# VectorE's order of norm rests and row maximum, and the place of GpSimd's weight part, in a vision tower's attention

**Trace summary.** One profiled execution on the slowest core, in us unless ns is written; L12 is line 12 of the kernel. 1 busy time (PEld: TensorE's weight loads), 2 busy tenths in 40 slices (PEclk: granted clock), 3 DMA queues, 4 the chain that ended last, 5 costly groups with the idle time before them and its releaser, 6 DMA issues. The chain is left out here.

```text
span 2154.4 us, 52647 instructions
## 1 busy us (share of the span) xinstructions
PE 1769.2 (82%) x17731; PEld 1589.9 (74%) x17731; DVE 1592.7 (74%) x3866; ACT 1090.0 (51%) x2208; POOL 1271.9 (59%) x1653
## 2 busy tenths in 40 slices
PE   3789999899899898998998988137699999965875
PEld 3678887778778777877787876137699999965875
DVE  3578998889888888888888874488886555643664
ACT  2256666656666666666665654023355555631322
POOL 4366777778777777777777763301225556543553
PEclk8799999999999999999999985568899999987998
DMA  2435566566656666666666542451122665417341
GB/s 74 120 110 156 156 178 179 171 180 186 182 170 181 182 179 175 181 183 173 180 182 180 166 139 86 140 197 50 49 68 86 240 237 183 153 35 260 63 121 29
DMA packets 155588, 321.04 MB, mean 149 GB/s; under 512 B 40521, under 2 KB 97330, under 8 KB 155340
## 3 DMA queue, kind: packets, MB, share of 16 engines
q1 hardware_dynamic: 122348, 259.97, 40.5%
q0 software_dynamic: 25696, 40.79, 7.2%
q10 hardware_dynamic: 7296, 17.12, 2.3%
HBM read 356.64 MB, written 124.48 MB: 223 GB/s over the span
## 5 line engine op out<-in xcount | busy, mean ns | idle before, releaser
L1059 DVE TENSOR_REDUCE s_row_max<-psum 100x4 f32<-100x800 f32 (+2 forms) x320 | 283.3, 901 | 39.4 <-PE psum L632 31.7
L880 ACT ACTIVATE s_p_k<-psum 100x800 f32<-100x800 f32 (+2 forms) x320 | 240.7, 778 | 109.7 <-PE psum L660 109.7
L1593 POOL DMA_INDIRECT out_rows<-s_c_y,s_c_idx_out x106 | 113.3, 1069 | 290.4 <-DVE s_c_y L1776 267.1
L175 PE MATMUL psum<-s_w_hi,s_n1t_hi 128*100 128x384 f32 (+1 forms) x512 | 171.4, 335 | 95.5 <-DVE s_n1t_lo L1023 95.5
L1274 POOL TENSOR_TENSOR s_rstd<-s_var_eps,s_minus_half 100x2 f32<-100x2 f32 x192 | 138.0, 719 | 186.5 <-DVE s_var_eps L1004 186.4
L175 PE MATMUL psum<-s_wemb_hi,s_x_hi 128*100 128x192 f32 x768 | 206.6, 269 | 37.3 <-DVE s_x_lo L954 34.5
L1309 POOL TENSOR_SCALAR_AFFINE_SELECT s_p_k<-s_p_k 100x400 f32<-100x400 f32 (+2 forms) x320 | 194.1, 616 | 66.9 <-ACT s_p_k L880 65.8
L177 PE MATMUL psum<-s_wemb_hi,s_x_lo 128*100 128x192 f32 x768 | 200.9, 262 | 0.0
L1727 ACT ACTIVATE s_c_act<-psum,s_c_b 128x256 f32<-128x256 f32 x318 | 132.8, 468 | 134.3 <-PE psum L1649 94.1
L176 PE MATMUL psum<-s_wemb_lo,s_x_hi 128*100 128x192 f32 x768 | 200.4, 261 | 0.0
L1665 PE MATMUL psum<-s_c_w,s_c_act_hi 128*128 128x384 f32 x636 | 188.4, 364 | 7.9 <-DVE s_c_y L1776 7.7
(11 more groups left out here) (254 smaller groups left out, 6037.5 us busy)
## 6 DMA issues: line engine op xcount, KB each, us to landing
s_c_w<-w_parts SPq DMA_DIRECT2D x53, 1536.0 KB
s_c_w<-w_parts SPq DMA_DIRECT2D x53, 1152.0 KB
s_x_in<-in_x SPq DMA_DIRECT2D x64, 600.0 KB
s_u_w<-w_parts ACTq DMA_DIRECT2D x19, 1536.0 KB
s_q_stack<-qk_dram SPq DMA_DIRECT2D x384, 75.0 KB, 2.6
s_k_stack<-qk_dram SPq DMA_DIRECT2D x384, 75.0 KB, 2.6
s_c_rows<-sorted_rows SPq DMA_DIRECT2D x53, 452.0 KB
expert_in<-s_packed SPq DMA_DIRECT2D x64, 353.1 KB
```

Of the source, the lines that this page charges most:

```text
L175: eng.matmul(out, a_hi, b_hi, start=first, stop=False)
L880: ins = act.activation(dst.rearrange("p (s a) q -> p a s q", a=2), t_banks[:, :, at0:at0 + (b - a) * n].rearrange("p a (s q) -> p a s q", ...
L1059: ins = dve.tensor_reduce(rmax[at.u % 2][:, t, 0:HEADS].rearrange("p (a s) -> p a s", a=2)[:, :, a:b], s_banks[:, :, at0:at0 + (b - a) * n ...
```

**Old kernel.**

| | before |
|---|---|
| median of three runs | 2154.35 us |
| the profiled execution's own time | 2156.19 us |
| its span | 2154.4 us |
| TensorE (PE) busy | 1769.2 us, 82% |
| VectorE (DVE) busy | 1592.7 us, 74% |
| ScalarE (ACT) busy | 1090.0 us, 51% |
| GpSimd (POOL) busy | 1271.9 us, 59% |
| mean granted TensorE clock | 0.905 |

**Reference program.**

```python
tokens = einsum('bpi,di->bpd', patches, W) + b            # 196 patches of 768 numbers
h = layernorm(concat([cls, tokens]) + pos) * gamma + beta  # first norm (image's own)
x = layernorm(h)                                           # second norm, ahead of attention
q, k, v = split(x @ w_qkv.T)
q, k = q*cos + rotate_half(q)*sin, k*cos + rotate_half(k)*sin
p = softmax(where(causal, q @ k.T / 4, min))
h = h + (p @ v) @ w_proj.T
x = layernorm(h)
common, unique = mix of 4 + 4 experts, picked by argmax(x @ Ws + b), FFN 192 -> 768 -> 192
out = h + common + dropped * unique                        # dropped: rows beyond an expert's capacity
```

**Change tried.** Four edits, all in the attention stage. VectorE: the rest of the norm ahead of attention (`n1_lo`) moves from the head of a step to the end of the step before it, and the statistics of the embedded image (`stats1`) from the end of a step to the head of the next; `normalise` goes ahead of `stats2`, and the last row maximum behind `qk_lo`. GpSimd: the lo half of the weight chunk (`chunk_lo_part`) moves from near the end of a step to the next step, between the mask and `affine`; where it stood, GpSimd waits until VectorE has taken the embedding's second half (`emb_sum[1]`). The list of steps in which rows are sorted out (`turn_of`) keeps its faster pace for two steps more.

```diff
-            turn_of.append(max(ready_step(batch_of(j)) + 1, before + (1 if before < IMAGES else j % 2)))
+            turn_of.append(max(ready_step(batch_of(j)) + 1, before + (1 if before < IMAGES + 2 else j % 2)))
...
                 def step(s):                       # VectorE
                     i = s.image
-                    n1_lo(i(2))
+                    stats1(i(1))
                     row_max(i(4), 1)
                     rope(i(2), 0)
                     rope(i(2), 1)
                     patches_lo(i(0))
                     row_max(i(4), 2)
+                    normalise(i(6))
                     stats2(i(1))
-                    normalise(i(6))
-                    row_max(i(4), 3)
                     att_lo(i(6))
                     qk_lo(i(2), 0)
                     qk_lo(i(2), 1)
+                    row_max(i(4), 3)
                     add_router_bias(i(7))
                     residual(i(6))
                     sum_rows(i(0), 0)
...
                     sum_rows(i(0), 1)
-                    stats1(i(0))
+                    n1_lo(i(1))
...
                     root(i(1), 0, norm1)           # GpSimd
                     causal(i(6), 3)
+                    chunk_lo_part(Step(s.n - 1))
                     affine(i(1))
                     rope_sum(i(2), 0)
                     rope_sum(i(2), 1)
...
                     sort_turn(s.n, 1)
-                    chunk_lo_part(s)
+                    if s.n < IMAGES:
+                        pool.wait_ge(emb_sum[1], s.n + 1)
                     causal(i(5), 2)
```

**Effect.** The kernel now needs 1.6% less time.

The kernel after takes 2121.06 us, the median of four runs (2118.6 to 2124.23), beside 2156.3 us for the kernel before (four runs, the three known ahead of the forecast among them). The ratio is 0.9839, with a 95% interval of 0.9813 to 0.9866: about 35 us less.

The account below looks back on a forecast made before the run. TensorE and VectorE were taken to bound the 18 to 20 us image loop together. About 1.15 us saved and 0.9 us lost per step, over 64 steps, gave -16 us: 2138 us, range 2098 to 2178 us.

Parts of the forecast that it names:

- The 16 us: Whole kernel: about 1.15 us saved in a mean step less 0.9 us lost, over 64 steps, giving -16 us.
- about 74 and 58: TensorE over 64 images: 1.15 us a step saved before the query and key product; 0.9 us lost to rotary sums.
- 0.6 us in a quiet step: TensorE ahead of the query and key product: the norm's rest starts near 720.1 instead of 720.71, gaining about 0.6 us.
- 1.12 us at most in one with routing work: Steps where routing work makes VectorE late: putting the norm's rest ahead of the 1.12 us statistics gains up to 1.12 us.
- 1.15 us in a mean step: Attention loop: saving taken for a mean step, set against 0.9 us lost, over 64 steps.
- TensorE waits about 1.5 us a step for the rest of the norm: Ahead of the query and key product: 95.5 us of waiting in the span, about 1.5 us for each of 64 images.
- some 58 us are given back: Query and key transpose: later rotary sums make TensorE wait up to 1 us, about 0.9 us on average.
- about 0.3 us for the weight part: GpSimd chain: the 1.01 us part only partly fits a 0.67 us gap; statistics end 1.0 us later, rotary sums 1.3.
- The moves of normalise and the row maximum: VectorE: normalise before the second norm and the last row maximum later avoid waits for GpSimd's later chain; no work removed.

**Why the forecast had the direction and not the cause.**

The main cause of the measured 35 us is that GpSimd's weight part no longer runs beside VectorE's routing work. Before the change, it and the mask behind it (1.01 and 0.55 us) held a routing operation of 0.19 us to 1.7 us in every second step of the steady part, TensorE then waited about 2.3 us for the rest of the norm ahead of attention, and its granted clock fell to 0.84 to 0.92 in 16 of 21 of the steps behind. With GpSimd's edits alone the kernel took 2087.85 us, 69 us less than before; with only a wait added that keeps the weight part, at its old place, behind VectorE's embedding sum, it took 2098.43 us, 58 us less. VectorE's new order gave nothing: alone it took 2160.35 us beside 2156.77 us, and on top of GpSimd's edits it cost 33 us, of which 27 us came back when norm rest and statistics alone were exchanged back.

So the forecast had the direction by luck: it took its whole gain from VectorE's order, and counted the move that gained, that of the weight part, as a cost. The 16 us are luck as well. TensorE's idle time fell by 16.6 us over the span, but as 42.0 us less for the rest of the norm and 25.4 us more for the rotary sums, where the forecast had about 74 and 58; and the 20.9 us of busy time that went while the mean granted clock rose from 0.905 to 0.921 have no term in it. Its own terms do not give the 16 us either. It put the saving at 0.6 us in a quiet step and 1.12 us at most in one with routing work, but summed with 1.15 us in a mean step; 1.12 us would give 14 us faster at the best, and 0.6 us alone 19 us slower.

Point by point, with a forecast of 2138 us (-16 us) against 2121 us ("quiet" is a step in which no VectorE operation is held up):

- *TensorE and VectorE bound the step together, and TensorE waits about 1.5 us a step for the rest of the norm.* The wait held; that norm, called the first in the forecast, is the second by the reference, the one ahead of attention. But the 1.5 us is a mean of two kinds of step, about 0.93 and about 2.3 us, and the forecast had no cause for the second but "routing work, in which VectorE is late". The trace of before had it: a 100x32 operation of 1.71 us that ends 0.06 us after GpSimd's mask. That missing term is the step of the forecast that failed. It was worth 1.53 us in the held step (19.74 against 18.21 us) and 1.72 us in the step behind it at the lower clock (19.93 us).
- *With the rest first, a quiet step gains about 0.6 us.* It gained 0.10 us: TensorE's wait went from 0.93 to 0.83 us. The estimate let ScalarE's rounded half follow the transpose within half a microsecond. The timeline of ScalarE before the change shows that the third norm stands ahead of it:

```profile
718.54 0.99 ACT L811 ACTIVATE s_packed<-s_packed,s_shift,s_rstd 100x192 f32<-100x192 f32 x2
719.43 0.76 ACT L833 ACTIVATE s_packed<-s_packed,s_shift,s_rstd 100x64 f32<-100x64 f32 x2
720.10 0.47 ACT L842 CAST s_n1t_hi<-psum 96x400 fp32r<-96x400 f32 x1
```

  The half ends at 720.57, and VectorE's rest began at 720.71 in the old order already: there was 0.14 us to win, not 0.6.
- *A step with routing work gains up to 1.12 us by the order.* Those steps did come down, with TensorE's wait from 2.36 to 0.83 us, but the time came with the removed hold. With VectorE's order alone, routing operations of 1.72 us stayed; TensorE's wait for the rest of the norm fell from 95.5 to 76.3 us over the span, the wait for the rotary sums grew from 8.1 to 22.8 us, and the mean step was 19.56 us beside 19.47 us.
- *The statistics come about 1 us later, and the chain over GpSimd, with the weight part in it, makes TensorE wait at the query and key transpose; some 58 us are given back.* The mechanism was right and the size too large: the wait there is 0.36 us, 33.5 us over the span beside 8.1 us before. The steady step is 18.75 us where a quiet step of before took 18.21 us; the part of that which the two waits do not give was not traced. The forecast counted the wait from a TensorE that came 0.6 us earlier, which it did not. It also charged about 0.3 us for the weight part: with GpSimd's edits alone, the part stands in the same chain and most steps take 18.2 to 18.4 us, so that it fits into the slack that was there.
- *The moves of normalise and the row maximum keep VectorE from waiting for the later chain.* Shown for the two together: with the weight part moved and norm rest and statistics exchanged, but without these two moves, the kernel took 2153.91 us, and TensorE waited 40.0 us over the span for VectorE's attention output, 0.3 us with them.

The Trainium skill bears on the hold: the page "SBUF — State Buffer", section "SBUF: two separate sides", says that VectorE and GpSimd share a pair of ports as an exclusive lock: of a VectorE operation with two SBUF inputs and a GpSimd operation that reads SBUF, the one that starts first has the pair for its whole instruction, and the other fully blocks. The trace agrees that the VectorE operation, which has two such inputs, was blocked: 1.71 us in place of 0.19 us. It differs in the rest: in the kernel before, this operation is recorded as starting at 737.23 us, 0.15 us ahead of the weight part, and it waited through two GpSimd instructions. That the lock is what held the operation is this page's account; the runs show that the hold goes when GpSimd waits.

What stays open: the 10 us between GpSimd's edits alone and the added wait alone (in the latter some steps still reach 20 us); the pace of the sorting steps, which was never run by itself; and what decides on the granted clock. Five of the 21 waits of about 2.3 us before the change were followed by a quiet step at the full clock, and with the exchange on GpSimd's edits steps with much the same waits ran at 1.00 and at 0.92.

**What to carry to other kernels.**

Look for the same instruction at two durations: a tiny operation that takes almost nine times its usual time, and ends with another engine's instruction, names the neighbour to move or to hold back, and one wait on the engine with slack can be worth more than an order on the busy one. Before moving an operation ahead on its engine, read when its last input really comes: the producer's own queue may already set that time. Where a change has several parts, time them apart, since here one part gained 69 us and the other lost 33 us of it.

**What the runs showed of the hardware.**

- A VectorE operation of 0.19 us that started beside GpSimd's issue of an indirect DMA waited through the two GpSimd instructions that followed, 1.01 and 0.55 us, and ended 0.06 us after the second. The issue alone did not hold it: in the kernel after, the same operation ran beside such an issue in 0.19 us. With VectorE's edits alone, an operation of the same kind ended 0.08 us after the first of the two. GpSimd's mask by itself, which has a single input, held the operation too (516 ns in place of 193 ns at the median). An operation of 0.16 us with a single input, too, took 1.13 us in the kernel after, and ended 0.03 us after a mask of 1.08 us.
- A step at a mean granted clock of 0.91 or 0.92 was about 1.6 to 1.7 us longer than a like step at 1.00. The same 212 TensorE instructions took 17.28 us at 1.00 and 18.91 us at 0.91 before the change, and 17.32 us at 1.00 and 18.92 us at 0.92 with the exchange on GpSimd's edits; a mean of 0.91 means that part of the step ran at the lower of the two levels, 1.2 in place of 2.4 GHz. Before such a step of the kernel before, TensorE had waited 2.36 us; in the kernel after, with waits of 0.83 and 0.36 us, the clock stayed at 1.00. With the exchange on GpSimd's edits, steps with waits of 0.83 and 0.66 us ran at 1.00 in some stretches and at 0.92 in others, so the length of the waits does not by itself tell the clock.
